# Expert weights loaded into attention's freed buffers, and the experts and the combination in one block, in a transformer layer on one core

## The chip, the cores and the metric

The kernel runs on one core of a Trainium2 chip. The metric is the device time of one execution in microseconds (us); lower is better. TensorE is called PE, VectorE DVE, ScalarE ACT, GpSimd POOL, SyncE SP. DMAs are issued by SP, ACT and POOL and are moved by 16 DMA engines that all of them share.

## The reference, cut to what matters

```python
mod = (_silu(L0_c) @ L0_wmod).reshape(4, 6, 1, -1)         # sa, ca, ga, sb, cb, gb
h = _layernorm(x) * (1 + ca) + sa                           # x: 4 x 1024 x 256
x = x + ga * attention(h)        # 16 heads, 4 key/value heads, width 128, causal
h = _layernorm(x) * (1 + cb) + sb
probs = softmax(h @ router_w.T)                             # 32 experts
rw, sel = top_k(probs, 4); rw = rw / sum(rw)
for e in range(32):              # w_tok is 0 for a token that did not choose e
    out += w_tok[:, None] * ((silu(h @ gate_w[e].T) * (h @ up_w[e].T)) @ down_w[e].T)
x = x + gb * out
```

## The kernel before

**Attention** is one block of the program. Each engine's order of work is written by a planner (`jobs`, `plan`): every step has an engine, a due time, a duration and the steps it needs, and the plan is fixed at build time. The block also does the second layer norm of each tile of 128 tokens as soon as the tile's last head is summed (`stats2`, `rstd2`, `norm2`, `shift2`), stores the normalised rows (`h2`), finds the four experts of each token (`top`, `hot`, `rank`, `slots`) and writes the token's number into a table in DRAM, `idtab`, with four indirect DMAs per tile (`scatter`, line 1078). At the block's end DVE works out from the counts of each expert which expert each of the 160 slot tiles belongs to (lines 962 to 996). The last of these values is `moved`.

At the start of the block SP loads x and the modulation rows and then, for each projected key or query piece, swaps the halves of 64 partitions with two DMAs inside `room_plain` (lines 502 and 503). POOL needs them for the rotary product (line 1003).

The expert weights have two parts of gate and up weights, `gu[0]` and `gu[1]` (3.1 MB each; one for each half of the 256 inputs) and the down weights `dn` (3.1 MB). `gu[1]` is loaded by ACT into `room_plain` once its last rotary use is over (line 792, near 1747 us), `gu[0]` into `room_probs` at the end of ACT's work in the block (line 822), and `dn` into a buffer of its own, `wd`, by the first instruction of the next block (line 1465).

**Experts** is a second block, a pipeline of 160 slot tiles. For each tile SP loads 128 token numbers (`ids`, line 1399), POOL gathers the 128 rows (`xg`, line 1411), PE transposes them, multiplies by gate and up (line 1444), transposes the product (1452) and multiplies by down (1459). ACT copies and takes the Silu, DVE multiplies it with the up half (`act_out`, line 1499) and copies the result, ACT stores two tiles at a time into `ydram` (line 1487). PE can run two tiles ahead of `act_out`, not more.

**Combination** is a third block. For each of 32 token tiles POOL gathers four rows per token from `ydram` (line 1561, `yg`), and DVE weighs and sums them (lines 1600 and 1603), multiplies by the gate (1606) and adds x (1610). `place_batch` (lines 1575 to 1586) works out where the rows of 8 tiles lie; it runs once before the loop and once at the head of each of the four rounds. `positions` (1569, 1570) copies one tile's positions and weights into one of four small buffers, so gathers run at most four tiles ahead. SP loads x in four parts and stores the output in eight.

## Time and profile before

| | |
|---|---|
| median of three runs | 2330.07 us (2325.56 to 2334.68) |
| the profiled execution | 2320.34 us |
| its span from first to last instruction | 2318.5 us |
| PE busy in the span | 1962.5 us, 85% |
| DVE, ACT, POOL busy | 1536.3, 1212.8, 1202.4 us |

The profile is one execution. Times in it count from the first instruction. An instruction's row has its start, its duration and, in brackets, how long the engine sat idle before it and what ended that. "issue" is idle time for which the profile shows no wait.

### The profile page before, as it was taken

What the parts mean: (1) busy time and instruction counts of PE and PEld (TensorE: products, weight loads), DVE (VectorE), ACT (ScalarE), POOL (GpSimd) and SP (SyncE); (2) the same over time, 40 slices, a digit from 0 to 9 for tenths busy, and PEclk for the clock granted to TensorE, in tenths of its full rate; (3) what the DMA queues carried; (4) which work ended last, traced back from release to release, by engine and by line L of the source; (5) the groups of instructions that cost most, each with busy time, mean ns of one, the idle gap of its engine ahead of it and who ended that gap; (6) DMA issues with size and microseconds to landing.
All of it is one profiled execution on the core that took longest, in us unless ns stands there. A gap on an engine that the chain in (4) does not pass through costs nothing. (4 is left out here: it accounts for less than half of the span.)

```text
span 2318.5 us, 41239 instructions
## 1 busy us (share of the span) xinstructions
PE 1962.5 (85%) x12005; PEld 1660.5 (72%) x12006; DVE 1536.3 (66%) x3154; ACT 1212.8 (52%) x2891; POOL 1202.4 (52%) x1351
## 2 busy tenths in 40 slices
PE   4499999999999999999999999999999379996000
PEld 3388888888888888888888877888887267775000
DVE  4267777788676768777776777677778424344666
ACT  1355565766555567656565766655566234443000
POOL 0543343588343338853343787333457455553776
PEclk8699999999999999999999999999999789998555
DMA  8321212223021214221221213121212365556443
GB/s 295 107 74 24 73 29 69 70 75 104 21 73 28 69 33 105 47 89 28 64 78 24 85 44 94 28 69 28 69 37 90 102 154 163 161 162 156 137 145 115
DMA packets 131875, 198.24 MB, mean 86 GB/s; under 512 B 43156, under 2 KB 94228, under 8 KB 126744
## 3 DMA queue, kind: packets, MB, share of 16 engines
q1 hardware_dynamic: 90760, 127.84, 19.9%
q0 software_dynamic: 17920, 37.84, 6.4%
q10 hardware_dynamic: 23024, 30.41, 4.0%
q8 instruction: 91, 1.49, 0.3%
q14 instruction: 80, 0.66, 0.1%
HBM read 109.43 MB, written 44.65 MB: 66 GB/s over the span
## 5 line engine op out<-in xcount | busy, mean ns | idle before, releaser
L1003 POOL TENSOR_TENSOR room_plain<-room_plain 128x512 f32<-128x512 f32 x160 | 206.5, 1291 | 580.8 <-DMA room_plain<-room_plain 580.6
L725 ACT ACTIVATE room_probs<-banks,negmax 128x896 f32<-128x896 f32 (+7 forms) x512 | 379.7, 743 | 202.9 <-DVE negmax L846 201.6
L852 DVE TENSOR_TENSOR pt<-banks,pt 128x512 fp32r<-128x512 f32 x576 | 388.0, 685 | 124.6 <-ACT pt L733 121.0
L846 DVE TENSOR_REDUCE negmax<-banks 128x1 f32<-128x896 f32 (+7 forms) x512 | 378.9, 751 | 80.0 <-PE banks L599 74.6
L733 ACT CAST pt<-banks 128x512 fp32r<-128x512 f32 x576 | 331.7, 589 | 189.0 <-PE o_ps L544 102.8
L608 PE MATMUL banks<-ident_sb,room_probs 128*128 128x128 f32 x2304 | 314.2, 273 | 3.1 <-ACT room_probs L725 2.9
L542 PE MATMUL banks<-kbuf,qbuf 128*128 128x512 f32 (+3 forms) x768 | 281.0, 366 | 18.6 <-POOL qbuf L1016 13.2
L608 PEld LDWEIGHTS banks<-ident_sb,room_probs 128*128 128x128 f32 x2304 | 265.2, 141 | 33.3 <-ACT room_probs L725 4.4
L542 PE MATMUL o_ps<-pt,vbuf 128*128 128x512 f32 x576 | 257.8, 448 | 14.9 <-DVE pt L852 13.8
L544 PE MATMUL banks<-kbuf,qbuf 128*128 128x512 f32 (+3 forms) x768 | 265.6, 346 | 0.0
L543 PE MATMUL banks<-kbuf,qbuf 128*128 128x512 f32 (+3 forms) x768 | 265.5, 346 | 0.0
L880 DVE SCALAR_TENSOR_TENSOR ysum<-banks,rrow,ysum 128x256 f32<-128x256 f32 x480 | 231.1, 481 | 20.8 <-PE banks L544 2.6
L544 PE MATMUL o_ps<-pt,vbuf 128*128 128x512 f32 x576 | 226.7, 394 | 0.0
L543 PE MATMUL o_ps<-pt,vbuf 128*128 128x512 f32 x576 | 226.5, 393 | 0.0
L1411 POOL DMA_INDIRECT xg<-h,ids x160 | 150.7, 942 | 122.7 <-PE bank L1435 50.2
L1010 POOL TENSOR_TENSOR rot<-rot,room_plain 128x512 f32<-128x512 f32 x160 | 205.7, 1286 | 14.4
L1016 POOL TENSOR_TENSOR qbuf<-rot,qbuf 128x512 fp32r<-128x512 f32 x128 | 165.1, 1289 | 61.6 <-ACT qbuf L716 61.6
L542 PEld LDWEIGHTS banks<-kbuf,qbuf 128*128 128x128 f32 x768 | 146.8, 191 | 45.2 <-POOL qbuf L1016 17.0
L840 DVE TENSOR_TENSOR rot<-banks,room_plain 128x512 f32<-128x512 f32 x160 | 110.1, 688 | 92.9 <-ACT room_plain L708 84.6
L1561 POOL DMA_INDIRECT yg<-ydram,pos x128 | 129.3, 1010 | 66.9 <-DVE pos L1570 35.2
L543 PEld LDWEIGHTS banks<-kbuf,qbuf 128*128 128x128 f32 x768 | 146.4, 191 | 20.1
L1499 DVE TENSOR_TENSOR act_out<-bank,sig 128x96 f32<-128x96 f32 x160 | 41.3, 258 | 178.7 <-ACT sig L1476 177.6
(193 smaller groups left out, 4578.8 us busy)
## 6 DMA issues: line engine op xcount, KB each, us to landing
room_plain<-room_plain SPq DMA_DIRECT2D x320, 128.0 KB, 2.3
wbuf<-wsplit SPq DMA_DIRECT2D x15, 1536.0 KB, 7.2
ydram<-y ACTq DMA_DIRECT2D x80, 256.0 KB, 2.6
wobuf<-wosplit SPq DMA_DIRECT2D x15, 1024.0 KB, 8.9
room_plain<-in_L_attn_x_dram SPq DMA_DIRECT2D x8, 512.0 KB, 4.1
xagain<-in_L_attn_x_dram SPq DMA_DIRECT2D x32, 128.0 KB
h<-hrow SPq DMA_DIRECT2D x32, 128.0 KB
x<-ysum SPq DMA_DIRECT2D x8, 512.0 KB, 3.3
```

What stands on the lines that cost most here:

```text
L542: pe.matmul(out, a(0), w(0), start=start, stop=False)
L543: pe.matmul(out, a(0), w(1), start=False, stop=False)
L544: return pe.matmul(out, a(1), w(0), start=False, stop=stop)
L608: last = pe.transpose(into[:, h * P:(h + 1) * P], turned_from(n, h, j * P, (j + 1) * P), ident_sb[:])
L725: act.activation(turned_from(n, h, 0, w), scored(s, 0, w), ACT.Exp, bias=negmax[:, s % 8:s % 8 + 1], scale=1.0, accum_out=lsum[:, n % 4, h ...
L733: act.copy(pt[:, a % 2, 0, :], bank("turn", n, j)).then_inc(pthi_done, 1)
L846: dve.tensor_reduce(negmax[:, s % 8:s % 8 + 1], scored(s, 0, w), AX_X, ALU.max, negate=True).then_inc(max_done, 1)
L852: dve.tensor_tensor(pt[:, a % 2, 1, :], bank("turn", n, j), f32(pt[:, a % 2, 0, :]), ALU.subtract).then_inc(pt_emptied, 1)
L880: dve.scalar_tensor_tensor(out=t, in0=y, scalar=r, in1=t, op0=ALU.mult, op1=ALU.add).then_inc(sum_done, 1)
L1003: pool.tensor_tensor(swapped[:, r % 2, :], swapped[:, r % 2, :], sin_sb[:, c * CW:(c + 1) * CW], ALU.mult).then_inc(sin_done, 1)
L1010: pool.tensor_tensor(rot[:, r % 2, :], rot[:, r % 2, :], swapped[:, r % 2, :], ALU.add).then_inc(rot_done, 1)
L1016: pool.tensor_tensor(rot_dest(p, unit, 1), rot[:, r % 2, :], f32(rot_dest(p, unit, 0)), ALU.subtract).then_inc(rotlo_done, 1)
```

## The change

- `gu[0]` no longer waits for `room_probs`. The buffers `ht` and `wbuf` (used by the projections) become one array, `room_split`, and `gu[0]` is loaded there, piece by piece beside `gu[1]`, on ACT's queue near 1747 us. It is read from `gu_copy`, a copy of `gu[0]` in DRAM that one DMA on SP's queue makes near the start ("copy up").
- `dn` is loaded in four pieces into `room_probs` within attention, when the last transpose of the probabilities is done. Line 822's loads and line 1465's are gone. The small values of the block's end move from `room_probs` into `rot`.
- The last two tiles' scatters wait in the plan for the last `shift2`, so that the last tile's layer norm goes first on POOL.
- Experts and combination are one block. DVE computes all four `place_batch` before the experts' pipeline. POOL goes from its last expert gather to the combination's gathers, after a wait for the stores of `ydram`; there are eight sets of `yg` in place of four. SP loads the gate rows and all of x when its last `ids` load is issued. ACT does the first of the four weighted terms in place of DVE; DVE's copies of positions and weights (1569, 1570) are gone; the loop over batches is written out.

```diff
@@ plan
-                add("POOL", ("scatter", b, t, j), lazy, 126, [("slots", b, t)])
+                add("POOL", ("scatter", b, t, j), lazy, 126, [("slots", b, t), later(b == B - 1 and t >= T - 2, "shift2", b, T - 1)])
+    add("SP", ("copy up", 0), BEGIN[2 * T], 300, [])
     for k in range(WPIECES):
-        add("ACT", ("experts", k), BEGIN[TILES], 10, [("rot low", PROJ[-1], UNITS - 1)])
+        add("ACT", ("experts", k), BEGIN[TILES], 20, [("rot low", PROJ[-1], UNITS - 1), ("copy up", 0)])
+    for k in range(WPIECES):
+        add("ACT", ("down", k), BEGIN[TILES] + 1000, 10, [("turn", TILES - 1, T - 1)])
@@ attention
+                elif step == "copy up":
+                    sp.dma_start(gu_copy, gu[0]).then_inc(up_copied, 16)
...
                 act.dma_start(room_plain[:, k * n:(k + 1) * n], gu[1, :, k * n:(k + 1) * n]).then_inc(experts_loaded, 16)
+                act.dma_start(room_split[:, k * n:(k + 1) * n].bitcast(F32), gu_copy[:, k * n:(k + 1) * n]).then_inc(experts_loaded, 16)
+            def load_down(k):
+                n = E * D // WPIECES
+                if k == 0:
+                    act.wait_ge(pt_filled, pt_index(TILES, 0))
+                act.dma_start(room_probs[0:FI, k * n:(k + 1) * n], dn[:, k * n:(k + 1) * n]).then_inc(experts_loaded, 16)
...
-            act.wait_ge(pt_filled, pt_index(TILES, 0))
-            for k in range(WPIECES):
-                act.dma_start(room_probs[:, k * n:(k + 1) * n], gu[0, :, k * n:(k + 1) * n]).then_inc(experts_loaded, 16)
@@ experts, sync
             stepped(sp, step)
-            for u in range(FU // 2):
-                sp.wait_ge(y_stored[u], 16 * (M // FU))
+            sp.dma_start(gb[:].rearrange("p b d -> p (b d)"), rows_dram[0:1].rearrange("a b d -> a (b d)").broadcast_to([P, B * D])).then_inc(gb_loaded, 16)
+            for b in range(B):
+                sp.dma_start(x_all[:, b * T:(b + 1) * T], x1[b:b + 1].rearrange("o (t p) d -> p (o t) d", p=P)).then_inc(x1_loaded[b], 16)
...
@@ experts, gpsimd
             stepped(pool, step)
+            pool.wait_ge(pos_steps, POS_STEPS * B)
+            for u in range(FU // 2):
+                pool.wait_ge(y_stored[u], 16 * (M // FU))
+            for t in range(B * T):
+                u = t % CU
+                if t >= CU:
+                    pool.wait_ge(summed, (t - CU + 1) * TOPK)
+                for j in range(TOPK):
+                    pool.indirect_dma_start(yg[u][j][:], None, ydram, bass.IndirectOffsetOnAxis(ap=pos_all[:, t, j:j + 1], axis=0)).then_inc(y_gathered[u], 16)
@@ experts, scalar
-            act.dma_start(wd[0:FI].rearrange("p e d -> p (e d)"), dn).then_inc(weights_loaded, 16)
...
+                act.activation(acc[:, u, :], yg[u][0][:], ACT.Copy, scale=w4_all[:, t, 0:1]).then_inc(weighted, 1)
@@ experts, vector
+            for b in range(B):
+                place_batch(b)
             stepped(dve, step, 3)
```

On SP's queue, at the start of attention (`mod` are the modulation rows, `xagain` is x for the second norm, the rows of 64x512 are the swaps). Before:

```order
L476 DMA room_plain<-in_L_attn_x_dram 128x4x256 x2
L492 DMA mod<-rows 128x256 x3
L481 DMA xagain<-in_L_attn_x_dram 128x256 x2
L476 DMA room_plain<-in_L_attn_x_dram 128x4x256
L502 DMA room_plain<-room_plain 64x512
L503 DMA room_plain<-room_plain 64x512
```

Now:

```order
L481 DMA room_plain<-in_L_attn_x_dram 128x4x256 x2
L497 DMA mod<-rows 128x256 x3
L537 DMA gu_copy<-in_gate_up_dram 48x16384
L486 DMA xagain<-in_L_attn_x_dram 128x256 x2
L481 DMA room_plain<-in_L_attn_x_dram 128x4x256
L507 DMA room_plain<-room_plain 64x512
L508 DMA room_plain<-room_plain 64x512
```

The copy, 48 rows of 64 KB, stands ahead of the first swaps.

On POOL, at the end of attention (`ysum` is the tile's sum, `rstd` and `hrow` belong to the last tile's layer norm, `idtab` is the scatter). Before:

```order
L1036 TENSOR_TENSOR ysum<-ysum,xagain 128x256
L1078 DMA idtab<-tok,slot_all 131072x1 x4
L1059 TENSOR_TENSOR rstd<-mv,eps 128x1
L1060 TENSOR_TENSOR rstd<-mv,minus 128x1
L1062 TENSOR_TENSOR rstd<-rstd,mhalf 128x1
L1064 TENSOR_TENSOR rstd<-rstd 128x1
L1070 TENSOR_TENSOR hrow<-hrow,mod 128x256
L1072 TENSOR_TENSOR hrow<-hrow,mod 128x256
L1078 DMA idtab<-tok,slot_all 131072x1 x4
```

Now:

```order
L1051 TENSOR_TENSOR ysum<-ysum,xagain 128x256
L1074 TENSOR_TENSOR rstd<-mv,eps 128x1
L1075 TENSOR_TENSOR rstd<-mv,minus 128x1
L1077 TENSOR_TENSOR rstd<-rstd,mhalf 128x1
L1079 TENSOR_TENSOR rstd<-rstd 128x1
L1085 TENSOR_TENSOR hrow<-hrow,mod 128x256
L1087 TENSOR_TENSOR hrow<-hrow,mod 128x256
L1093 DMA idtab<-tok,slot_all 131072x1 x8
```

Four scatters have moved behind the last tile's layer norm, next to the last four.

On DVE, from the last instruction of attention to the first products of the experts. Before:

```order
L995 TENSOR_TENSOR room_probs<-room_probs 128x32
L996 SCALAR_TENSOR_TENSOR moved<-room_probs,ebase_sb 128x32
L298 UNCONDITIONAL_BRANCH
L1491 UNCONDITIONAL_BRANCH
L1499 TENSOR_TENSOR act_out<-bank,sig 128x96 x3
L1505 COPY y<-bank 128x256
```

Now (the six rows from 1539 to 1550 stand there four times):

```order
L1011 SCALAR_TENSOR_TENSOR moved<-rot,ebase_sb 128x32
L302 UNCONDITIONAL_BRANCH
L1534 UNCONDITIONAL_BRANCH
L1539 TENSOR_TENSOR hots<-at_all,iota_sb 128x1024
L1541 CAST slot_f<-slot_all 128x32
L1543 TENSOR_TENSOR hots<-hots,moved 128x1024
L1546 TENSOR_REDUCE shift_f<-hots 128x32
L1548 TENSOR_TENSOR slot_f<-slot_f,shift_f 128x32
L1550 CAST pos_all<-slot_f 128x32
...
L1559 TENSOR_TENSOR act_out<-bank,sig 128x96 x3
L1565 COPY y<-bank 128x256
```

All positions are computed between the last value of attention and the first `act_out`.

## Rows read from the trace of the kernel before

**Rows 1.** Windows: us, busy of each engine, PE clock, DMA share, GB/s
```profile
110.00:1820.00 1710.00, 1670.15 (x10374) 1416.58 (x10374) 1269.46 (x2421) 1054.43 (x2348) 885.04 (x1012) 1.00 0.22 59
1820.00:1868.00 48.00, 3.83 (x19) 2.24 (x19) 10.25 (x43) 2.00 (x6) 14.54 (x19) 0.55 0.55 150
1868.00:2130.00 262.00, 243.78 (x1440) 206.93 (x1438) 106.18 (x320) 125.40 (x481) 147.98 (x158) 0.99 0.60 159
2130.00:2319.00 189.00, 0.00 (x0) 0.00 (x0) 114.35 (x294) 0.00 (x0) 129.34 (x128) 0.50 0.46 138
```

**Rows 2.** Timeline of the start, and the window 70 to 86
```profile
67.17 0.91 SPq L481 DMA_DIRECT2D xagain<-in_L_attn_x_dram  x2
86.63 0.55 SPq L502 DMA_DIRECT2D room_plain<-room_plain  x1
89.62 1.28 POOL L1003 TENSOR_TENSOR room_plain<-room_plain 128x512 f32<-128x512 f32 x1 [6.62 <-DMA room_plain<-room_plain]
70.00:86.00 16.00, 5.70 (x16) 3.52 (x17) 2.45 (x15) 7.43 (x17) 6.10 (x12) 0.50 0.22 62
```

**Rows 3.** DMA: issue with KB and us to landing; window in gu[0]'s load
```profile
wd<-in_down_dram ACTq DMA_DIRECT2D x1, 3072.0 KB, 17.1
1838.00:1840.00 2.00, 1.01 (x4) 0.34 (x4) 0.72 (x5) 0.00 (x0) 1.39 (x3) 0.50 1.00 418
```

**Rows 4.** Timeline of the end of attention
```profile
1822.99 1.06 POOL L1078 DMA_INDIRECT idtab<-tok,slot_all  x1 [0.17 <-issue]
1827.85 0.21 POOL L1059 TENSOR_TENSOR rstd<-mv,eps 128x1 f32<-128x1 f32 x1
1829.14 0.60 ACT L768 ACTIVATE hrow<-ysum,rstd 128x256 f32<-128x256 f32 x1 [10.15 <-POOL rstd L1064]
1833.55 1.66 ACTq L822 DMA_DIRECT2D room_probs<-in_gate_up_dram  x3
1839.60 0.95 POOL L1078 DMA_INDIRECT idtab<-tok,slot_all  x1 [0.30 <-issue]
1842.74 0.19 DVE L996 SCALAR_TENSOR_TENSOR moved<-room_probs,ebase_sb 128x32 f32<-128x32 f32 x1
```

**Rows 5.** Timeline of the start of the experts
```profile
1846.63 0.34 ACTq L1465 DMA_DIRECT2D wd<-in_down_dram  x1
1864.69 0.98 POOL L1411 DMA_INDIRECT xg<-h,ids  x1 [24.14 <-DMA ids<-idtab]
1871.86 0.26 DVE L1499 TENSOR_TENSOR act_out<-bank,sig 128x96 f32<-128x96 f32 x1 [28.93 <-ACT sig L1476]
```

**Rows 6.** Timeline of DVE: first and last instruction of one place_batch
```profile
2136.71 1.22 DVE L1575 TENSOR_TENSOR hots<-at_all,iota_sb 128x1024 f32<-128x1024 uint32 x1 [6.78 <-DMA gb<-rows]
2140.80 0.18 DVE L1586 CAST pos_all<-slot_f 128x32 uint32<-128x32 f32 x1
```

**Rows 7.** From experts to combination: last stores, their landing, the first gather
```profile
2128.42 2.00 ACTq L1487 DMA_DIRECT2D ydram<-y  x2
DMA to landing us min/median/max: 2.1/2.2/2.4
2142.09 1.55 POOL L1561 DMA_INDIRECT yg<-ydram,pos  x1 [28.16 <-DVE pos L1570]
```

**Rows 8.** The combination's gathers: line 1561 (ns min/median/max), two of them
```profile
L1561 POOL DMA_INDIRECT yg<-ydram,pos x128: 942/946/1911, 2142.1 to 2309.1; - x128
2188.89 1.91 POOL L1561 DMA_INDIRECT yg<-ydram,pos  x1 [0.30 <-DVE pos L1570]
2309.13 1.00 POOL L1561 DMA_INDIRECT yg<-ydram,pos  x1 [0.30 <-issue]
```

**Rows 9.** Timeline of DVE: first term of the last tile
```profile
2312.16 0.35 DVE L1600 TENSOR_SCALAR cacc<-yg,w 128x256 f32<-128x256 f32 x1 [2.03 <-DMA yg<-ydram,pos]
```

**Rows 10.** Late in the experts' pipeline: SP's last loads of token numbers, and a window
```profile
2095.97 10.40 SPq L1399 DMA_DIRECT2D ids<-idtab  x6
2104.00:2120.00 16.00, 15.49 (x95) 13.30 (x94) 6.66 (x21) 8.14 (x32) 6.25 (x7) 1.00 0.99 135
```

More of the change, by code:

```diff
@@ L818, in _ @@
                     load_experts(*which)
[L819 to L823 removed]
+                elif step == "down":
+                    load_down(*which)
+            act.wait_ge(experts_loaded, 16 * 3 * WPIECES)
         @block.vector
@@ L1348, in experts @@
         y_stored = [sem(f"y_stored{u}") for u in range(FU // 2)]
-        weights_loaded = sem("weights_loaded")
+        x_all = sb("x_all", [P, B * T, D])
+        yg = [[sb(f"yg{u}_{j}", [P, D]) for j in range(TOPK)] for u in range(CU)]
+        acc = sb("cacc", [P, CU, D])
+        gb = sb("gb", [P, B, D])
+        pos_all = sb("pos_all", [P, B * T, TOPK], U32)
+        hots = sb("hots", [P, T, TOPK, E])
+        slot_f = sb("slot_f", [P, T, TOPK])
+        shift_f = sb("shift_f", [P, T, TOPK])
+        pos_steps = sem("pos_steps")
+        gb_loaded = sem("gb_loaded")
+        x1_loaded = [sem(f"x1_loaded{b}") for b in range(B)]
+        y_gathered = [sem(f"y_gathered{u}") for u in range(CU)]
+        weighted = sem("weighted")
+        summed = sem("summed")
+        added = sem("added")
+        stored = sem("out_stored")
         gather_go = sem("gather_go")
```

188 lines of the change are left out of this document (67 added, 121 removed).

## The prediction, made before the run

> **What bounds the kernel now.** I read first the busy time of the engines by stretches. It shows four parts with different limits. From 110 to 1820 us PE is busy 98% of the time: attention is bound by PE, and the change touches little of it. From 1820 to 1868 nothing is busy, PE 3.8 of 48 us: the chip waits. From 1868 to 2130 PE is busy 93%: the experts' pipeline is bound by PE. From 2130 to the end PE does nothing and POOL is the busiest, 129 of 189 us [rows 1]. So the time can come from the second and the fourth part. The timeline of each says what ends last there.
>
> *The gap.* The last scatter starts at 1839.60 and DVE's last value is written at 1842.93 [rows 4]. The next block's first instruction, ACT's load of the down weights, comes at 1846.63. POOL's first gather starts only at 1864.69, released by the load of the token numbers, and DVE's first product at 1871.86 [rows 5]. The token numbers are 0.5 KB; they landed only as the down weights did: those took 17.1 us, to 1863.7 [rows 3].
>
> *The combination.* POOL issues 128 gathers between 2142.09 and 2309.13, one each 1.315 us. Their median is 0.946 us with 0.30 us between two, 1.246 together, so POOL is the bound and 127 x (1.315 - 1.246), 8.8 us, are lost to longer ones such as the 1.91 us at 2188.89 [rows 8]. Ahead of the first gather lie 12 us after the last store's issue: landing, block end, the gate's load, DVE's positions [rows 7].
>
> **The change, part by part.**
>
> *The copy at the start.* The DMA that makes `gu_copy` (3.1 MB read and as much written) stands on SP's queue at 67.2 us, ahead of `xagain`, one load of x and the first swaps, issued at 86.63 [rows 2]. The DMA engines are busy 22% from 70 to 86 [rows 2], so about 16 us are free. No DMA from DRAM to DRAM stands in this trace. Nearest rows: 418 GB/s while `gu[0]` is loaded, which is 7.5 us, and the down weights, 3.1 MB in 17.1 us, 184 GB/s, with large rows like the copy's [rows 3]. The first ends near 79; the second, started at about 70 behind what is queued ahead of it, near 87, and the swaps would be 1 to 2 us late. I take 0.5 us. What is queued behind it is the first swap, on it POOL's rotary product at 89.62, on that the first scores; a delay there is paid in full.
>
> *Eight loads near 1747 instead of four.* They move 6.2 MB; at 418 GB/s 15 us, behind which small loads for the last tiles' norms queue. These are issued a tile or two ahead. I take 0.5 us, bounds 0 and 3.
>
> *The end of attention.* Four scatters (1822.99 to 1827.85, 4.9 us) leave the path of the last tile's norm. Its first step can start when the tile's statistics are ready, 4.3 us sooner (about 1823.5). DVE's last value comes that much earlier. POOL has the four scatters still to issue, between shift and last scatters. Estimate: 1.29 us from its first step to ACT's norm, as now, then norm, transposes and shift in 3 us, so near 1827.8; eight scatters of about 1.26 us end near 1838.0 in place of 1840.55, 2.5 us sooner. Against it, four down loads are now issued by ACT in front of four of the last tile's casts, 0.55 us each as in the row of line 822 [rows 4]; ACT is busy 62% in attention [rows 1] and waits at each cast, so of 2.2 us I let 0.6 through (bounds 0 and 2.2). I take POOL, the later one by path: 1.9 us. The next block begins near 1844.7. The down weights, begun near 1809, are in long before.
>
> *The gap.* With no large load in flight, token numbers land like a small DMA, 2.2 us (store row of rows 7). From the block's first instruction: about 1 us to SP's first load, 2.2 to land, and from first gather to first product 7.2 us as now [rows 5]: a product could come at 1855. But DVE now has four `place_batch` ahead of it. One takes 2136.71 to 2140.98, 4.27 us [rows 6], four 17.1. They end at 1861.8. So DVE holds the pipeline, and the first product comes near 1862 in place of 1871.86: **9.9 us gained**, with about 7 left on the table. PE can run only two tiles ahead and then idles, so it starts again at its lower clock level (granted share 0.5, that is 1.2 GHz, in idle stretches of the trace); before, PE had worked on the first tiles for some 4 us by the first product. I charge 1.0 us, bounds 0 and 2.
>
> Here a rule and a row meet. The row shows the small load held for 17 us beside a large one of another queue. The Trainium skill, "DMA: Bandwidth & Descriptors", section "Queues, rings and completion order", says that each DMA engine takes the rows it has work for in turn, a packet at a time, and that within one ring descriptors are consumed in order. By that rule a small DMA on the same queue behind a large one waits for all of it, which speaks against the copy's place at the start: the swaps would wait for its whole remainder, where taking turns, as the row of two queues shows it, would cost them a part. With a copy done by 87 both come to the 0.5 us taken.
>
> *The end of the experts.* SP now issues 4.7 MB of x and gate rows when its last token numbers are issued, near 2106, into a stretch where the DMA engines are busy 99% [rows 10]. At 418 GB/s that is 11.2 us of work, with 23 us until the last store. PE has eight tiles gathered ahead. I charge 1.0 us, bounds 0 and 6.
>
> *Start of the combination.* The last store is issued near 2130.0 and lands 2.2 us later [rows 7]. POOL waits for just that: first gather near 2132.5 in place of 2142.09, **9.6 us gained**. The positions are long ready and x is loaded.
>
> *Pace of the gathers.* Of the 8.8 us lost, some 3.5 go with the `place_batch` of each round beside a gather (0.96 us at 2188.89, four places [rows 8]), and more with DVE's small copies, now gone; what is left comes with output stores. I take **6.5 us gained**, bounds 3 and 8.8. Eight sets in place of four give nothing: a gather's data are used 3.0 us after its start [rows 8, 9], DVE is busy 3.6 us for a tile (114 us for 32, [rows 1]) and POOL 5, so POOL never waited for a buffer. A tile on DVE gets shorter, off the path.
>
> *The tail.* The last tile's first term goes to ACT: 0.60 us, by the 128 x 256 activation [rows 4] in place of 0.35 [rows 9], and one hand-over: 0.3 us lost. The rest (9.4 us from the last gather to the end) stays.
>
> **Sum**: 0.5 + 0.5 - 9.9 + 1.0 + 1.0 - 9.6 - 6.5 + 0.3 = -22.7 us (the 1.9 us of the block's end are within the 9.9). The span goes from 2318.5 to 2295.8, the profiled execution from 2320.34 to 2297.6, a factor of 0.990. That execution is 0.4% under the median of the runs; on 2330.07 the factor gives 2307.3 us.
>
> **Rivals.**
>
> 1. *The copy holds the first swaps.* For it: it stands ahead on their queue, and a copy inside DRAM both reads and writes there. At half the rate of the down weights, 92 GB/s, it ends near 104, the first swap lands near 106 in place of 89: 16 us lost, 7 gained in all, 2323 us; with half of that loss 2315. Against it: 16 idle us in front. By the page named above the wait would be for the whole copy, not for a share of it; the sum goes by the rows. Chance 0.14.
>
> 2. *The pace of the gathers stays.* If the longer gathers come from DMA traffic or from DVE's sums and not from positions and copies, that 6.5 is missing, and x arriving late among 99% busy engines costs up to 6: 2314 to 2320 us. For it: I know the cause of the longer ones only at the four rounds. Against: the median gather, 0.946 us, has DVE's sums beside it as nearly all have [rows 8]. Chance 0.12.
>
> 3. *Slower than before.* The same copy, slow enough to eat everything: it must delay the first swap by over 34 us (22.7 and 0.5%, 11.6) for a loss of 0.5%, so land after about 122 us, at under 60 GB/s for its 3.1 MB. For it: the start gives no other work to hide it. Against: the slowest bulk load of the rows, the down weights, has 184 GB/s [rows 3]. Chance 0.04.
>
> 4. *DVE's positions do not hold the experts*, because something makes them quicker or the block begins earlier: up to 6.7 us more, 2300 us. DVE's order is fixed, so 0.05.
>
> The forecast itself has 0.65, with 2299 to 2314 as its own range.
>
> **How the numbers follow.** 0.5% is about what a measurement of this kernel can tell from no change: 2318.4 us and 2341.7 us. The forecast, rival 4, most of rival 2 and half of rival 1 are faster: 0.84. The rest of rivals 1 and 2 is the same: 0.11. Rival 3 and unforeseen trouble in attention (a moved buffer, a planner's order that works out worse on ACT near 1747) give 0.05. The predicted time is the forecast's, 2307. The range reaches down by the bounds of the costs taken (copy 0, no late x, all 8.8 of the pace, rival 4 in part) to 2296 and up to the middle of rivals 1 and 2, 2321.
>
> **What the new profile would show.** The first swap issued near 86.6 and POOL's first rotary product at 89.6 to 91. The last scatter starting near 1837.5. The first gather of the experts near 1849, but the first `act_out` near 1863 (1862 and the 1 us of the first two terms), straight behind the last CAST of `pos_all`, with PE idle between. The first `yg` gather near 2125.6 (its own gain and the gap's), 2 to 3 us after the last store. 128 gathers in about 160.5 us, hardly one above 1.2 us. The end 9.7 us after the last gather's start. I am wrong if the copy lands after 88 us, if the first product does not follow the positions, or if the gathers keep 1.31 us.

## The result, and the profile after

| | before | changed |
|---|---|---|
| median of 20 runs | 2333.95 us (2325.56 to 2340.44) | 2322.37 us (2315.80 to 2331.80) |
| ratio | | 0.9950, 95% 0.9939 to 0.9962 |
| profiled execution's span | 2318.5 us | 2320.8 us |

The changed kernel is 0.5% faster, half of the 1.0% forecast. The profiled execution before was quicker than every one of its timed runs, which is why the two spans show no gain. Timed twice more on other chips, the changed kernel had 0.9927 (0.9911 to 0.9942) and 0.9927 (0.9913 to 0.9940): the gain is 12 to 17 us, never the forecast 23.

Because single executions differ by several us, the account below is made from the distances between landmarks, and from more than one profile: two of the kernel before and three of the changed kernel, with those of four experiments beside them. The landmarks are starts of instructions: POOL's add of x for the last but fifth tile of attention (near 1755), the same for the last tile, DVE's first `act_out`, the first and the last `yg` gather.

| us | before | changed | e4 | e5 | e2 | e16 |
|---|---|---|---|---|---|---|
| start to add near 1755 | 1755.3, 1758.8 | 1762.4, 1757.5, 1755.4 | 1753.7 | 1754.4 | 1754.8 | 1755.2 |
| to the last add of x | 66.8, 68.7 | 75.7, 73.0, 72.8 | 68.5 | 74.6 | 72.2 | 68.5 |
| to the first `act_out` | 49.8, 49.6 | 37.6, 36.0, 36.4 | 36.2 | 30.5 | 36.3 | 30.8 |
| to the first `yg` gather | 270.2, 270.6 | 270.3, 268.9, 267.5 | 267.1 | 265.9 | 263.2 | 261.5 |
| to the last `yg` gather | 167.0, 167.4 | 165.5, 165.0, 164.8 | 164.2 | 165.6 | 165.6 | 161.2 |
| to the end of the span | 9.4, 9.2 | 9.4, 9.3, 9.2 | 9.3 | 9.2 | 9.2 | 9.3 |

By the means of the first two columns the change lost 6.1 us late in attention, gained 13.0 up to the first product, 1.5 up to the first gather and 2.1 in the gathers: some 10.5 us in all.

The windows of the changed kernel, cut at the same landmarks as [rows 1], with the same columns:

```profile
110.00:1836.00 1726.00, 1672.04 (x10374) 1417.86 (x10374) 1273.25 (x2421) 1055.20 (x2350) 886.80 (x1014) 0.99 0.24 61
1836.00:1872.00 36.00, 8.20 (x31) 5.28 (x31) 23.13 (x62) 4.90 (x12) 19.32 (x24) 0.53 0.26 65
1872.00:2140.00 268.00, 244.64 (x1426) 207.55 (x1426) 109.30 (x326) 123.13 (x475) 145.10 (x153) 0.97 0.62 168
2140.00:2321.00 181.00, 0.00 (x0) 0.00 (x0) 73.86 (x160) 16.24 (x32) 127.94 (x128) 0.50 0.41 122
```

The idle stretch shrank from 48 to 36 us and the last from 189 to 181, while the stretch of the experts grew from 262 to 268 and attention grew too. Each of the four stretches hides more than one effect; they follow in order of time.

**Late attention.** The timeline of ACT's queue with the first and the last of the eight loads, how long the four of line 802 took to land (three numbers: least, median, longest), windows of the changed kernel, and ACT's and PE's rows at the place where it hurt:

```profile
1755.38 0.40 ACTq L801 DMA_DIRECT2D room_plain<-in_gate_up_dram  x1
1759.37 0.52 ACTq L802 DMA_DIRECT2D room_split<-gu_copy  x1
DMA to landing us min/median/max: 7.3/18.2/28.5
1765.00:1770.00 5.00, 4.78 (x34) 4.06 (x32) 4.89 (x12) 3.43 (x8) 3.10 (x6) 1.00 1.00 100
1780.00:1790.00 10.00, 6.34 (x39) 6.10 (x40) 4.58 (x13) 4.79 (x10) 5.47 (x8) 0.83 0.84 189
1783.00 0.60 ACT L775 ACTIVATE hrow<-ysum,rstd 128x256 f32<-128x256 f32 x1 [6.66 <-issue]
1783.66 0.69 PE L653 MATMUL banks<-ident_sb,hrow 128*128 128x128 f32 x2 [4.88 <-ACT hrow L775]
```

The four of line 801 took up to 25.1 us. The loads are on their way for 32 us, from 1755.4 to 1787.9: their 6.2 MB move at some 190 GB/s, not at the 418 of [rows 3], and in one window all DMA engines are busy while 100 GB/s move. ACT then sits idle 6.66 us ahead of the normalisation of a tile. The profile names no releaser for it; one of the three waits ahead of that instruction in the code is for the store of `h` two tiles back, which SP issued at 1764.6 into this crowd. The same idle time stands in the other two profiles of the changed kernel, 5.88 and 3.41 us; in the two before the tiles of this stretch have 2.04 us at most. PE waits 4.88 us for the row, and its granted clock falls to 0.83 in this profile (it stays at 1.00 from 1780 to 1790 in the other two, which lost 5 us all the same). The window from 1765 to 1770 has a DMA share of 0.51 with 159 GB/s in the first profile before and 0.08 in the second.

The last of the five steps from add to add takes 16.6 to 16.7 us in the changed kernel and 15.8 to 15.9 before. These 0.8 us of the 6.1 are not the eight loads': e4 keeps them. ACT's four loads of the down weights stand there, from 1824.2 to 1825.5; that they are the cause is not shown by a run of its own.

**The end of attention.** A block is over when every engine has left it. In all profiles of this study POOL is the last to leave, and the engines enter the next block 1.6 us behind it. In the code POOL waits there until all its scatters have landed. POOL's leaving, before and now (the time is in the middle):

```profile
L298 POOLq COMPARE_BRANCH  x1: 38/38/38, 1844.9 to 1844.9; - x1
L302 POOLq COMPARE_BRANCH  x1: 38/38/38, 1856.7 to 1856.7; - x1
```

DVE leaves at 1843.0 before and 1854.5 now, so its last value is not what ends the block. Before, the last scatter starts 17.5 us behind the last add of x and POOL leaves 5.3 and 5.2 us after that start, with `gu[0]` on its way beside the scatters. In the changed kernel it starts after 14.8 us and POOL leaves 3.8, 2.2 and 2.6 us later. From the last add to the next block it is 19.3 us in place of 24.4: 5.1 of the 13.0 us gained up to the first product.

**The gap.** DVE's last value of attention, its first instruction of the new block, POOL's first gather, DVE's last position and first product, and PE's wait:

```profile
1854.23 0.19 DVE L1011 SCALAR_TENSOR_TENSOR moved<-rot,ebase_sb 128x32 f32<-128x32 f32 x1
1858.40 1.23 DVE L1539 TENSOR_TENSOR hots<-at_all,iota_sb 128x1024 f32<-128x1024 uint32 x1 [3.98 <-PEq L302]
1862.27 0.98 POOL L1441 DMA_INDIRECT xg<-h,ids  x1 [8.42 <-DMA ids<-idtab]
1875.44 0.18 DVE L1550 CAST pos_all<-slot_f 128x32 uint32<-128x32 f32 x1
1875.66 0.42 DVE L1559 TENSOR_TENSOR act_out<-bank,sig 128x96 f32<-128x96 f32 x2
1875.97 0.45 PE L1490 MATMUL bank<-ident_sb,act_out 128*96 128x128 f32 x1 [4.91 <-DVE act_out L1559]
```

The small load of token numbers lands at once now: the first gather stands 3.9 us behind the block's first instruction on DVE, where it stood 18.1 behind ACT's [rows 5]. The product comes straight behind the last position, 17.3 us after the block's first instruction, where it came 25.2 after it before: the other 7.9 of the 13.0 us. That is the step as forecast. PE pays for having idled. The first 5 us from the first product, and the next 5, in the changed kernel and then in the second profile before:

```profile
1875.66:1880.66 5.00, 4.69 (x16) 4.17 (x17) 1.10 (x4) 1.48 (x5) 2.48 (x4) 0.50 0.39 100
1880.66:1885.66 5.00, 5.00 (x28) 4.38 (x27) 2.05 (x6) 2.39 (x9) 2.58 (x3) 0.85 0.35 99
```
```profile
1877.12:1882.12 5.00, 5.00 (x28) 4.61 (x28) 1.76 (x6) 2.48 (x10) 3.78 (x5) 0.81 0.43 110
1882.12:1887.12 5.00, 5.00 (x34) 4.51 (x33) 2.17 (x7) 2.78 (x12) 3.78 (x5) 1.00 0.55 150
```

PE is as busy by the clock on the wall, but does 44 matmuls in place of 62: granted 0.50 is the 1.2 GHz level. This is the worst of the profiles: the other two of the changed kernel have 47 and 56, the first profile before 66.

**The end of the experts.** SP's loads of the gate's rows and x, their landing (x, then the last ten stores of `y`, now and before: KB each, median us), DVE's copy of `y`, and the first gather:

```profile
2113.40 0.34 SPq L1425 DMA_DIRECT2D gb<-rows  x1
2113.78 20.37 SPq L1427 DMA_DIRECT2D x_all<-x  x4
x_all<-x SPq DMA_DIRECT2D x4, 1024.0 KB, 21.3
ydram<-y ACTq DMA_DIRECT2D x10, 256.0 KB, 8.7
ydram<-y ACTq DMA_DIRECT2D x10, 256.0 KB, 2.4
2130.32 0.42 DVE L1565 COPY y<-bank 128x256 f32<-128x256 f32 x1 [3.67 <-DMA ydram<-y]
2145.96 0.94 POOL L1451 DMA_INDIRECT yg<-ydram,pos_all  x1 [25.44 <-DMA ydram<-y]
```

The stores take 8.7 us where they took 2.4. DVE waits for a free buffer of `y`, PE behind it, and POOL at the end for the last of the stores.

**The gathers.** The line of the 128 gathers (ns least, median, longest), and the timeline of one tile:

```profile
L1451 POOL DMA_INDIRECT yg<-ydram,pos_all x128: 942/946/1204, 2146.0 to 2311.5; - x128
2199.68 0.95 POOL L1451 DMA_INDIRECT yg<-ydram,pos_all  x1 [0.30 <-issue]
2200.55 1.53 DVE L1576 SCALAR_TENSOR_TENSOR cacc<-yg,w_all,cacc 128x256 f32<-128x256 f32 x3 [2.78 <-ACT cacc L1532]
2200.93 0.95 POOL L1451 DMA_INDIRECT yg<-ydram,pos_all  x1 [0.30 <-issue]
2202.11 0.42 DVE L1579 TENSOR_TENSOR cacc<-cacc,gb 128x256 f32<-128x256 f32 x1
2202.18 1.17 POOL L1451 DMA_INDIRECT yg<-ydram,pos_all  x1 [0.30 <-issue]
2202.57 0.42 DVE L1583 TENSOR_TENSOR x_all<-x_all,cacc 128x256 f32<-128x256 f32 x1
```

The 1.91 us of a `place_batch` beside a gather [rows 8] is gone, and POOL never waits for a buffer: all its idle time is 0.30 us per gather. But one gather in nearly every tile takes 1.05 to 1.20 us. Of the 128, 36 are over 1.0: 27 have DVE's gate product and add of x beside their start, the other nine one or two of DVE's sums.

### The profile page after: what moved, and what is told of

Same layout as the page of the kernel before. It is cut to its first block and busy times, and to the rows that moved or that the text cites. A ratio compares the mean times of both kernels' runs of the same rounds, so it can differ in the third digit from the quotient of the medians.

```text
span 2320.8 us, 40758 instructions
## 1 busy us (share of the span) xinstructions
PE 1973.1 (85%) x12005; PEld 1668.5 (72%) x12006; DVE 1515.0 (65%) x3041; ACT 1230.0 (53%) x2923; POOL 1202.6 (52%) x1351
## 5 line engine op out<-in xcount | busy, mean ns | idle before, releaser
L549 PE MATMUL o_ps<-pt,vbuf 128*128 128x512 f32 x576 | 258.7, 449 | 22.7 <-DVE pt L866 21.6
L549 PE MATMUL banks<-room_split 128*128 128x512 f32 (+1 forms) x576 | 210.1, 365 | 4.9 <-POOL room_split L1065 4.9
L1025 POOL TENSOR_TENSOR rot<-rot,room_plain 128x512 f32<-128x512 f32 x160 | 205.7, 1285 | 14.4
L551 PE MATMUL banks<-room_split 128*128 128x512 f32 (+1 forms) x576 | 199.4, 346 | 0.0
L550 PE MATMUL banks<-room_split 128*128 128x512 f32 (+1 forms) x576 | 199.1, 346 | 0.0
L549 PEld LDWEIGHTS banks<-kbuf,qbuf 128*128 128x128 f32 x768 | 146.7, 191 | 43.5 <-POOL qbuf L1031 16.9
```

Source lines behind the costliest of these rows:

```text
L549: pe.matmul(out, a(0), w(0), start=start, stop=False)
L550: pe.matmul(out, a(0), w(1), start=False, stop=False)
L551: return pe.matmul(out, a(1), w(0), start=False, stop=stop)
L1025: pool.tensor_tensor(rot[:, r % 2, :], rot[:, r % 2, :], swapped[:, r % 2, :], ALU.add).then_inc(rot_done, 1)
```

## The experiments

Each was timed beside the kernel before on the same chip in five rounds; ratios are to that. Edits are of the changed kernel unless said.

### e1 and e3: the two kernels again

> The kernel before, unchanged, for a second profile and for what two equal kernels measure. The profiled execution before was 2320.34 us, under every timed run of that kernel (median 2333.95). Main theory: some 9 us of the 12 that the attention of the changed kernel lies behind between 780 and 1731 us are no effect of the change but come from the profile before having been a quick one: the new profile has a span of 2328 to 2335 us and its x adds near 1731 us come 5 to 12 us later than in the first profile. Rival: the changed kernel's attention is itself slower by 9 us (buffers elsewhere, the order on the engines), and the new profile repeats the first within 3 us up to there. Ratio 1.000 by both.

Measured: 1.0002 (0.9992 to 1.0012). Span 2324.4 us. The adds of x near 1731 come 3.4 us later than in the first profile, under the 5 to 12 expected, with swings of -4 to +5 on the way. Two executions of one kernel thus differ in attention by a good part of what had looked like the change's drift.

> The changed kernel, unchanged, for a second profile and to have its time beside the others'. Main theory: its profile was a slow one in attention. The second one has the x adds up to 1755 us no later than the kernel before, which took 1755.3 and 1758.8 in its two profiles, and keeps the four things that are the change's own: x add at 1765 to the last one 62 to 65 us (before 56.9 and 57.6), first product 36 to 38 us behind the last x add (before 49.8 and 49.6), last store of y to first gather of the combination 7 to 9 us (before 13.7), 128 gathers in 164.5 to 166 us (before 167.0 and 167.4). Ratio 0.994 to 0.996. Rival: attention is again late by 4 us or more at 1755 us: then it is the change's.

Measured: 0.9927 (0.9911 to 0.9942), just faster than expected. The add near 1755 stands at 1757.5, between the two of before, so the drift up to there was not the change's. The late stretch, first product and gathers are as expected; the last store of `y` to the first gather took 4.6 us, under the expected 7 to 9.

### e2: x is loaded after the stores

```diff
             stepped(sp, step)
+            for u in range(FU // 2):
+                sp.wait_ge(y_stored[u], 16 * (M // FU))
             sp.dma_start(gb[:]...
```

> The changed kernel with SP waiting for all the experts' stores before it loads the gate's rows and x. Main theory: these 4.7 MB hold the last stores of y (13.3 us for the longest) and through DVE's wait for them the last tiles; without them the first to the last product takes 257 to 259 us in place of 261.7 and from the last product to the first gather of the combination 5 to 6 us in place of 8.6. The x loads now lie beside the first gathers, where they take 11 to 20 us and must be there for the first output tile: DVE starts late but has slack (3.6 us a tile against POOL's 5.2); 0 to 2 us of the pace are lost. Total 3 to 6 us faster than the changed kernel, ratio to the kernel before 0.9925 to 0.994. Rival: the x loads cost nothing where they were (the PE's longer way is its cold clock alone), and beside the gathers they cost 2 to 6 us: ratio 0.995 to 0.998.

Measured: 0.9939 (0.9926 to 0.9953). First product to first gather 263.2 us, where the ten profiles with early x loads, four batches of positions in front and the eight loads together have 267.5 to 270.3, mean 268.3 (e4, which has them spread, 267.1): 5.1 us. The gathers took 165.6, so x landing beside them cost nothing. The last stores and the first gather:

```profile
ydram<-y ACTq DMA_DIRECT2D x6, 256.0 KB, 2.1
2126.52 0.95 POOL L1453 DMA_INDIRECT yg<-ydram,pos_all  x1 [19.07 <-DMA ydram<-y]
```

The loads of x were the cost at this place, by the trace. The time alone does not show it: 0.9939 lies between the changed kernel's own 0.9927, 0.9927 and 0.9950.

### e4: the second half of the eight loads spread out

```diff
+            def load_spread(k):
...
+                act.wait_ge(pt_filled, pt_index(TILES - WPIECES + k, 0) + 1)
+                act.dma_start(room_split[:, k * n:(k + 1) * n].bitcast(F32), gu_copy[:, k * n:(k + 1) * n])...
```
`room_split`'s four pieces go out one by one, each with the first transpose of one of the last four tiles.

> The changed kernel with the second half of the eight weight loads (the four from the copy) spread over the last four tiles of attention, one each, in place of all eight within 5 us near 1756. Main theory: the eight together hold the small loads and stores of h behind them, for 8 us between the x adds at 1765 and 1838; spread, the last x add lies 3 to 8 us nearer to that at 1765 than in the changed kernel (64.7 us apart there; before 57.0), and the ratio is 0.9915 to 0.994. Rival: what is lost in late attention comes from the clock and from ACT's order, and the spread loads only bring the same collision nearer to the end, where a late piece would also hold the first product: 0.995 to 0.998.

Measured: 0.9924 (0.9904 to 0.9944). The add near 1755 to the last 68.5 us against 72.1 to 77.5 in the twelve profiles that have the eight loads together, and 66.8 and 68.7 before. Landing of the four pieces, and the window that had PE at 6.34 of 10 us and clock 0.83:

```profile
DMA to landing us min/median/max: 4.4/5.0/8.3
1780.00:1790.00 10.00, 10.00 (x66) 8.53 (x65) 8.13 (x18) 6.66 (x14) 6.36 (x14) 1.00 0.15 38
```

The rival is refuted: nothing of it came back nearer to the end, the first product stands 36.2 us behind the last add. This too rests on the trace: in time, 0.9924 is no better than the changed kernel's 0.9927. With the same edit e10 and e16 have 69.8 and 68.5 us.

### e5: two of the four batches of positions behind the experts

```diff
-            for b in range(B):
+            for b in range(2):
                 place_batch(b)
             stepped(dve, step, 3)
+            for b in range(2, B):
+                place_batch(b)
```
POOL waits for each batch at its first gather.

> The changed kernel with two of DVE's four batches of positions (4.3 us each) ahead of the experts' pipeline and two behind it. Main theory: DVE holds the first product, the first act_out then comes 8 us sooner (9.6 us behind the block's first instruction on DVE, in place of 17.2), or 6 to 7 if gathers and first products are the limit by then; behind the pipeline the two batches lie beside the landing of the last stores, and POOL waits only for the first of the four: the combination loses 0 to 1 us. Total 5 to 8 us faster than the changed kernel, ratio 0.9915 to 0.993. Rival: PE idles less but starts no sooner, since it is held by the landing of the token numbers and the cold clock: under 2 us, ratio 0.994 to 0.996.

Measured: 0.9907 (0.9891 to 0.9922), a little better than expected. From the block's first instruction on DVE to the first product 11.4 us in place of 17.3, now held by the pipeline (7.6 us behind the first gather) and no more by DVE. And a second gain: PE is not made to idle. Its first 5 us:

```profile
1859.44:1864.44 5.00, 5.00 (x31) 4.56 (x30) 1.88 (x6) 2.62 (x10) 3.78 (x5) 0.88 0.39 105
```

First product to first gather 265.9 against the mean of 268.3: 2.4 us, which I put down to the clock. It is one profile against ten that spread over 2.8 us; e10 and e16, which have the same edit and late x loads, have 0.8 and 1.7 us less than e2. In time, the interval overlaps that of the changed kernel's two runs of 0.9927.

### e9: on the kernel before, the scatters behind the last shift alone

```diff
-                add("POOL", ("scatter", b, t, j), lazy, 126, [("slots", b, t)])
+                add("POOL", ("scatter", b, t, j), lazy, 126, [("slots", b, t), later(b == B - 1 and t >= T - 2, "shift2", b, T - 1)])
```

> The kernel before with one thing of the change alone: the scatters of the last two tiles come after the last tile's shift. Main theory: that is the whole gain at the end of attention: from the last x add to DVE's last value 16 to 16.5 us in place of 20.6 (20.64 and 20.65 in the two profiles before, 16.1 to 16.2 in every profile of the changed kernel). The next block's load of the down weights then starts 4.4 us earlier, and all behind it: ratio 0.998 (0.997 to 0.999). Rival: some of the 4.5 us come from the down weights' issue or from the tables' new places in the changed kernel; then 17.5 to 20 us, ratio 0.999 to 1.000.

Measured: 1.0001 (0.9988 to 1.0015). The main theory held for DVE's last value and missed the time. From the last add of x to that value it is 16.4 us in place of 20.6, so the reorder is that whole gain. But the next block begins 9.7 us behind it, not 3.9. ACT's loads of `gu[0]`, the last scatter, DVE's last value, POOL's leaving and the next block:

```profile
L822 ACTq DMA_DIRECT2D room_probs<-in_gate_up_dram x4: 334/452/673, 1836.3 to 1837.7; - x4
DMA to landing us min/median/max: 5.5/11.3/14.4
1844.36 0.95 POOL L1078 DMA_INDIRECT idtab<-tok,slot_all  x1 [0.30 <-issue]
1845.92 0.19 DVE L996 SCALAR_TENSOR_TENSOR moved<-room_probs,ebase_sb 128x32 f32<-128x32 f32 x1
L298 POOLq COMPARE_BRANCH  x1: 38/38/38, 1853.9 to 1853.9; - x1
1855.64 0.34 ACTq L1465 DMA_DIRECT2D wd<-in_down_dram  x1
```

The last scatter starts 14.8 us behind the last add, 2.7 sooner than before, but POOL leaves only 9.6 us after that start, where it was 5.3. `gu[0]` is late too: its last piece, issued by 1837.7 and up to 14.4 us under way, lands near 1852, and ACT, which waits for it, leaves 1.8 us ahead of POOL. What the reorder gains in starts it loses in landings, and the block ends 26.0 us behind the last add in place of 24.4. That the scatters and the large load hold each other is argued from this and from the changed kernel, where no large load is beside the last scatters and POOL leaves 2.2 to 3.8 us after the last one's start; no run moved the load alone. The reorder pays only together with the earlier loads.

### e6: four tiles deep

```diff
-CU, STORED, POS_STEPS = 8, 4, 6
+CU, STORED, POS_STEPS = 4, 4, 6
```

> The changed kernel with its gathers four tiles deep (CU = 4) in place of eight. Main theory: POOL never waits for a set of buffers, since DVE and ACT are done with a tile 8 us after its last gather's issue and a set comes round after 4 x 5.2 us; the 128 gathers take the same 164.5 to 166 us, ratio 0.994 to 0.996. Rival: depth carries POOL over the landing of x and over late gathers; then waits for DVE's sums appear ahead of gathers, 1 to 4 us in all: 0.996 to 0.998.

Measured: 0.9931 (0.9911 to 0.9951), gathers 165.0 us. Depth is worth nothing, as forecast.

### e7, e11: what lengthens the gathers

e7 has `range(1, 2)` in place of `range(1, TOPK)` in DVE's sum: it leaves out the third and fourth term, so its output is not the layer's. e11 writes the gate product and the add as `scalar_tensor_tensor` with a factor of 1.0.

> The changed kernel without the third and fourth term of the weighted sum: DVE does one SCALAR_TENSOR_TENSOR (0.51 us each) per tile in place of three; all gathers, ACT's first terms, the gate product and the add of x stay. Main theory: what lengthens gathers is DVE's two TENSOR_TENSORs per tile (a gather beside one takes 1.14 us on average, beside a SCALAR_TENSOR_TENSOR alone 0.97, beside neither 0.95), so leaving out 64 SCALAR_TENSOR_TENSORs saves 0 to 1.3 us of 165.5: the gathers take 164 to 165.5 us, ratio 0.9935 to 0.996. Rival: every operation of DVE with two inputs lengthens them; then more than half of the 7 us go: 161 to 162 us, ratio 0.992 to 0.994. Second rival, DMA traffic: no change at all.

> The changed kernel with the two TENSOR_TENSORs of each tile of the combination (gate product and add of x) written as SCALAR_TENSOR_TENSORs with a factor of 1.0: the same work, 0.51 in place of 0.42 us each. Main theory: gathers of 1.1 to 1.2 us, one for nearly every tile, disappear; the mean gather falls from 1.001 to 0.96 us and the 128 take 160 to 161.5 us in place of 165.5: 4 to 5.5 us faster than the changed kernel, ratio 0.992 to 0.9935. Rival: the longer gathers come from transfers that land beside them or from any operation of DVE; then 165 us or more, ratio 0.994 to 0.9965.

Measured, e7: 0.9899 (0.9879 to 0.9919), gathers 159.3 us, none above 1.05. e11: 0.9933 (0.9915 to 0.9951), 164.1 us, 20 above 1.1. Both main theories fell: the kind of the operation does not matter, and with two sums fewer the same two TENSOR_TENSORs lengthen nothing. So it is their place in time. Laying the starts of DVE's operations beside the gathers gives a sharp line: an add of x that ends 0.73, 0.77 or 0.83 us after a gather's start goes with gathers of 1.10, 1.13 and 1.20 us. A held gather ends 0.36 us after the operation that held it.

### e12 to e15: moving DVE's chain

DVE's chain starts from the landing of a tile's last gather, so it keeps its place relative to POOL's next ones. Small copies were put between the sums and the gate product, one (e12) or two (e13) without a wait, one (e14) or two (e15) with waits on both sides:

```diff
                 dve.wait_ge(summed, n + TOPK - 1)
+                dve.tensor_copy(shift_f[:, 0, 0:1], slot_f[:, 0, 0:1]).then_inc(filled, 1)
+                dve.wait_ge(filled, 1 * t + 1)
                 dve.tensor_tensor(acc[:, u, :], acc[:, u, :], gb[:, t // T, :], ALU.mult)...
```

> The changed kernel with one small operation of DVE more per tile of the combination: a copy of 128x1, about 0.2 us with its gap, between the weighted sum and the gate product. Theory, read from the five profiles so far: a gather is held when an operation of DVE with two inputs is running some 0.45 us after the gather's start, and then ends 0.36 us after that operation (an x add that ends 0.73, 0.77 or 0.83 us after a gather's start goes with gathers of 1.10, 1.13 and 1.20 us; one that ends after 0.91 us, so began after 0.49, with 0.95). DVE's chain starts from the landing of a tile's last gather and so keeps its place relative to POOL's gathers: it hits the fourth gather of nearly every tile. One copy shifts the gate product and the x add by 0.2 us, clear of that moment: gathers above 1.1 us fall from 23 to 29 to under 8, the 128 take 160 to 162 us in place of 165. More work on DVE makes POOL faster: ratio 0.9905 to 0.993 where the changed kernel had 0.9927 and 0.995. Rival: the lengthening follows the kind or number of DVE's operations; then 165 us or more.

> The same with two such copies, a shift of 0.4 us. Theory: now the gate product, where the x add was before, is running 0.45 us after a gather's start: it ends 0.7 to 0.85 us after it and the gather takes 1.05 to 1.2 us again. 20 or more gathers above 1.05 us, the 128 take 164 to 166 us; ratio as the changed kernel's, 0.9925 to 0.995. Rival (a shift of any length helps, or fillers as such): 160 to 162 us, as with one copy.

Measured: 0.9952 (0.9937 to 0.9967) and 0.9963 (0.9948 to 0.9977); gathers 165.7 and 164.2 us. e12 misses its theory, and e13 fits only in the time of its gathers, its ratio is above the forecast: the copies moved nothing. They ran beside their neighbours; in e12 the gate product begins 0.04 us behind the end of the sums, as in the changed kernel:

```profile
2204.64 0.15 DVE L1578 COPY shift_f<-slot_f 128x1 f32<-128x1 f32 x1
2204.75 0.42 DVE L1580 TENSOR_TENSOR cacc<-cacc,gb 128x256 f32<-128x256 f32 x1
```

> The changed kernel with one copy of 128x1 per tile between DVE's weighted sum and the gate product, and waits before and behind it, so that nothing runs beside it. Before, the copy without waits moved the gate product by 0.04 us only and the x add still ended 0.7 to 0.84 us after a gather's start. Theory (an operation of DVE with two inputs that runs 0.45 us after a gather's start holds it until 0.36 us after its own end): the shift is 0.15 to 0.2 us, the x add ends 0.9 to 1.05 us after a gather's start, having begun after 0.46; under 8 gathers above 1.1 us, the 128 take 160 to 162 us. Rival: the lengthening is tied to DVE's chain whatever its place (the chain starts from the landing of a gather, and a longer gather may come first and move the chain): 20 or more above 1.05 us, 164 to 166 us.

> The same with two such copies one behind the other, a shift of 0.3 to 0.4 us. Theory: the gate product now runs 0.45 us after a gather's start and ends 0.65 to 0.85 us after it, and the gather takes 1.0 to 1.2 us again: 164 to 166 us for the 128, or up to 1.5 less. Rival (every shift helps): 160 to 162 us.

> The changed kernel unchanged, beside the three others. Ratio 0.993 to 0.996; 164.5 to 166 us for the gathers, 20 or more of them above 1.1 us; first product 37 to 38 us behind the last x add.

Measured: e17, the changed kernel on the same chip, 0.9927 (0.9913 to 0.9940) and 164.8 us; e14 0.9917 (0.9901 to 0.9932), 159.4 us, no gather above 1.06; e15 0.9915 (0.9902 to 0.9929), 159.0 us. More work on DVE, and POOL's 128 gathers are 5.4 us faster. The whole times do not show this by themselves: the medians are 3.1 and 1.7 us under e17's, and the three intervals overlap. e17 itself is as expected in its gathers, its first product comes 36.4 us behind the last add and not 37 to 38. The line of e14's gathers, and one tile of e14 and of e15:

```profile
L1452 POOL DMA_INDIRECT yg<-ydram,pos_all x128: 945/949/1052, 2134.4 to 2293.7; - x128
2203.41 0.15 DVE L1580 COPY shift_f<-slot_f 128x1 f32<-128x1 f32 x1
2203.46 0.95 POOL L1452 DMA_INDIRECT yg<-ydram,pos_all  x1 [0.30 <-issue]
2203.59 0.42 DVE L1582 TENSOR_TENSOR cacc<-cacc,gb 128x256 f32<-128x256 f32 x1
2204.05 0.42 DVE L1586 TENSOR_TENSOR x_all<-x_all,cacc 128x256 f32<-128x256 f32 x1
```
```profile
2205.86 0.95 POOL L1452 DMA_INDIRECT yg<-ydram,pos_all  x1 [0.30 <-issue]
2205.91 0.15 DVE L1582 COPY shift_f<-slot_f 128x1 f32<-128x1 f32 x1
2206.10 0.42 DVE L1584 TENSOR_TENSOR cacc<-cacc,gb 128x256 f32<-128x256 f32 x1
```

That a shift helps is shown; that a moment 0.45 us after the start decides is refuted by e15, where the gate product runs at that moment and nothing is held. What fits the changed kernel is another rule, found behind these runs and put to the test by none: a gather is held when an operation of DVE with two inputs is running at its start and a second one follows it without a break; it then ends 0.36 us after the second. Over the changed kernel's timeline this gives 116 of 128 durations to 0.035 us. In the other 12 the operations are the sums: in nine it comes out 0.04 to 0.07 us too long, in three the second one begins 0.49 us after the gather's start and holds nothing. It is not complete: seven gathers of e12 and e13 are held to 1.06 or 1.07 us across a copy without waits, and for some 40 gathers or more of the kernel before, with its other operations on DVE, it comes out wrong. In e14 and e15 a copy with one input and a break stand at the gather's start. Beside this stands the Trainium skill, "SBUF — State Buffer", section "Who interferes with whom": a DVE instruction with two SBUF inputs contends with a GpSimd instruction that reads SBUF, by an exclusive lock. The trace agrees in that a held gather ends at a fixed distance, 0.36 us, behind the end of DVE's operation; it shows as well, in e15's gather of 0.95 us, that lying beside one such instruction is not enough.

### e10 and e16: the edits together

e10 is e2, e4, e5 and e12 in one kernel; e16 the same with e14's copy in place of e12's.

> The changed kernel with four edits together: the weights from the copy spread over the last four tiles, two of the four batches of positions behind the experts' pipeline, SP waiting for the last stores before it loads x, and one filler copy per tile of the combination. Main theory: each pays what it removes: 5 us (x add at 1755 us to the last one 68 to 70 us in place of 73.7), 8 us (first product 28 to 31 us behind the last x add, PE at full clock in the first 5 us of them), 3 us (last store to first gather 4.6), 3 to 5 us (gathers 160 to 162). Together 17 to 21 us under the changed kernel: 2290 to 2296 us beside a before of 2325, ratio 0.984 to 0.9875. Rival: they overlap (the gates of the x loads and the positions both end in the same wait of POOL for the first gather; the batches behind the pipeline hold the first output tile or the last stores), and only 10 to 14 us remain: 0.988 to 0.9905.

> The changed kernel with the weight loads from the copy spread over the last four tiles, two batches of positions behind the experts' pipeline, the loads of x behind the last stores, and the chained copy. The same four edits with the copy that moved nothing had a ratio of 0.989 (0.9871 to 0.9908) and 165.7 us for the gathers. Theory: the gathers take 161 to 163 us (the two batches of positions lie beside the first of them), all else as there: 3 to 4 us less, ratio 0.9865 to 0.989. Rival: 165 us or more and 0.989 to 0.990.

Measured: e10 0.9890 (0.9871 to 0.9908): the late stretch 69.8, first product 30.8 behind the last add, 4.7 us from the last store to the first gather, but gathers of 165.7 since its copy moved nothing. e16 **0.9859 (0.9842 to 0.9877)**, median 2291.55 us against 2324.45, 33 us faster than the kernel before and 16 faster than the changed kernel on that chip (2307.88). It is the best kernel of this study; all landmarks are in the table. Its windows:

```profile
1820.00:1850.00 30.00, 4.63 (x26) 2.91 (x25) 18.11 (x56) 2.49 (x9) 14.18 (x19) 0.58 0.27 69
1850.00:2114.00 264.00, 243.94 (x1440) 207.11 (x1439) 109.01 (x325) 125.40 (x481) 148.78 (x158) 0.99 0.59 158
```

## Why the prediction was wrong, by its own steps

The forecast was 22.7 us, the landmarks give some 10.5 and the three timings 12 to 17.

- **The copy at the start: +0.5. Right.** It landed 15.6 us after its issue at 66.39. POOL's first finished piece of K (`rot low`) starts at 93.8 and 95.8 us before and at 95.8, 95.4 and 92.8 changed. By the rule that the prediction took from the Trainium skill, "DMA: Bandwidth & Descriptors", section "Queues, rings and completion order", the swaps would have waited for its remainder; no run here shows that, since the copy was done by 82 and the first swap was issued at 85.7.
- **Eight loads near 1747: +0.5, bounds 0 and 3. This step failed: +5.3** of the 6.1 lost there, which e4 gets back. I priced 6.2 MB at 418 GB/s, a rate read in a window with only the last scatters beside the load and PE half idle [rows 3], and trusted that small transfers are issued a tile or two ahead. The loads moved at 190 GB/s among others and took 32 us, two tiles' time.
- **The end of attention: -1.9. The path was right, a term was missing: -5.1, and +0.8 ahead of it.** POOL is the later one, as forecast, and its last scatter starts 2.7 us nearer to the last add, where 2.5 stood. But the sum has no term for the landing of the scatters, and that became 2.4 us shorter with no large load beside them. ACT's down loads, 0.6 in the sum, are the likely cause of the 0.8. DVE's last value came 4.5 us sooner, and nothing waited for it.
- **The gap: -9.9, of which 1.9 are the step above. Right:** 8.0 forecast, 7.9 measured, and DVE's four batches hold the first product to 0.2 us.
- **Cold PE: +1.0, bounds 0 and 2. 2.4 by e5 alone**, 0.8 and 1.7 by e10 and e16 against e2: at the upper end of the bounds or a little above.
- **x at the end of the experts: +1.0, bounds 0 and 6. Mis-sized: 5.1** (e2).
- **Start of the combination: -9.6. Right to half a us by itself.** From the last pair of stores to the first gather it is 13.7 us before and 4.6 and 4.7 in e2 and e16, where no x is on its way: 9.0 gained. The changed kernel's own 7.8, 4.6 and 5.2 have part of the cost of x in them.
- **Pace of the gathers: -6.5, bounds 3 and 8.8. This step failed: -2.1.** I put the longer gathers down to positions and small copies and argued that DVE's sums lie beside nearly all gathers, the median one too. That excluded nothing: what counts is which operations stand at a gather's start. Rival 2 named DVE's sums or traffic as the cause; it was the operations of DVE with two inputs, not the traffic.
- **Tail: +0.3.** 9.2 to 9.4 us, as before: nothing lost.

What came was nearest to the rival with the pace unchanged and x late, and beside it a collision that no rival named. That the miss is not larger is in part luck: the scatters' quicker landing, 2.4 us, stood nowhere in the sum and paid for nearly half of what the eight loads cost. The cause of 6.66 us of ACT's idle time in late attention is argued from the code; that the bunching of the eight loads costs the stretch its time is shown by e4, where that tile has 2.24 us of it.

## What to carry to other kernels

Loading early is not free: a bulk load competes with small transfers of the stage it moves into, so price it at the rate it gets there and spread it in pieces. At the end of a block look for the engine that leaves last, and at what it waits for: an earlier last instruction is worth nothing if its landing is later by as much (e9). And when instructions of two engines lengthen each other, look at where one starts in the other's sequence: the pattern can lock, and a small delay can break it.

## What the runs showed of the hardware

- A gather by POOL takes 0.95 us, and up to 1.20 when two back-to-back operations of DVE with two inputs cover its start. One copy of 128x1 with waits (0.15 us, 0.2 with its gaps) between the sums and the gate product took 5.4 us off 128 gathers; the same copy without waits moved nothing.
- Eight loads of 768 KB issued within 4.5 us took up to 28.5 us to land; four of them issued 15 to 17 us apart took 4.4 to 8.3.
- A DMA of 3.1 MB from DRAM to DRAM landed after 15.6 us.
- After an idle wait PE did 44 matmuls in 10 us at a granted clock of 0.50 and 0.85, against 62 where it had been at work just before the first product; the other profiles have 47 and 56, against 66.
- The engines entered the next block 1.6 us after POOL, the last of them, had left attention, in every profile. POOL left 2.2 to 3.8 us after the start of its last scatter with no large load beside it, and 5.2 to 9.6 with one.
- Profiles of one kernel differ in attention by up to 7 us at the same instruction (1755.4 and 1762.4).
